# Attention bursts on eight cores: rows of maxima for eight heads at the end of a gap, both maxima of a burst in one VectorE instruction

## The chip, the cores and the metric

The kernel runs on the 8 cores of one Trainium2 chip. Each core takes 4 of the 32 images and shares nothing with the others. The metric is the device time of the slowest core in microseconds. Before the change it is 154.48 (median of 3 runs, 154.36 to 154.67).

## The reference

Each 256 x 256 image goes through three stages. The first is a Haar transform in three levels, whose bands are scaled by gates: a sigmoid for the approximation, a softmax over three logits for the bands of each level. The second is attention with 16 heads of 16 channels over 256 tokens, where the value matrix is the key matrix. The third is a feed-forward layer with ternary weights and clipped inputs, whose scale is one maximum over all of the tensor.

```
h = tok(x)                       # Haar, gates, inverse Haar
n = layernorm(h)
q, k = n @ Wq, n @ Wk            # v = k
h = h + softmax(q k^T * scale) v @ Wo + bo
xn = layernorm(layernorm(h), eps=0.001) * gamma + beta
h = layernorm(h) ... h + ffn(xn) # ternary weight, inputs clipped at 128/max|xn|
```

## The kernel before, in words

The first 44 us are a ramp: images are loaded, transformed on VectorE, and the projections and first scores of image 0 are made. Then `run(slot)` goes through the four images (slot `s` works on image `i = s`), and a tail of some 25 us finishes the last heads, the residual, the feed-forward layer and the output.

Within a slot TensorE goes through the 16 heads in pairs (`slot`, L1081). At every even `h` stands a **burst** (L990): for two heads the scores (`score`, L975, written transposed, keys by queries, for the exponentials), and for two heads that lie `LEAD` = 10 further the maxima pieces (`piece`, L956, queries by keys, from which only the row maximum is taken). The matmuls of a burst use 32 rows of the array each, so four of them run side by side. After a burst comes a **gap**, named here by its head (gap 0, 2, ... 14), in which the other work of this and the neighbouring images is dealt out: `values` (probabilities times values, L1009), projections of the next image (`project`, L918), transposes of the outputs by token (`tokens`), of attention (`heads_by_column`), of the next input and of the feed-forward input (`transposes`), and the output projection (`by_token`, L925). In slot 0, where there is no earlier image, filler matmuls (`wake`, L1040, counts in `WARM_SLOT`) stand in the gaps.

The path of a maximum is this. VectorE's `piece` (L741) reduces one bank `ps_m` of 512 columns to two columns of `negm`. A burst may not begin before the maxima of the pieces before it are done (`piece_free`, L946, `max_ok`), as the two banks are used again each time. `maxima_rows` (L939) transposes the maxima of four heads to four rows; ScalarE copies them to `mT` (`max_row`, L414); SyncE sends them by DMA into the free half of `qx` (`max_rows`, L293), where the score matmul subtracts them. `score_free` (L966) waits for this DMA (`mrow_in`) at every fourth head. The exponentials (L501) of two heads follow each burst on ScalarE, and its other work is dealt out after them in the order written in `slot` (L495). A burst also waits for the exponentials of the one before it.

All orders are written out by hand; each engine runs its own program in order, and semaphores (`wait_ge`) link them.

Of the kernel before, what the change touches and what calls it, by code (L numbers as in the profile page):

```python
# [56 lines left out]
WARM_SLOT = {0: 2, 6: 3, 10: 3, 12: 1, 14: 3}  # L57

def build(nc, x, gate_w, gate_b, attn_w, ffn_w, rows, out):  # L60
# [3 lines left out]
    with ctx:  # L64
# [36 lines left out]
        mT = sb("mT", [4, QUADS, T])  # L101
# [35 lines left out]
        ps_m = [pb(f"ps_m{b}") for b in range(2)]  # L137
# [142 lines left out]
        def quads_done(i, q):  # L280
            return QUADS * i + q + 1
# [11 lines left out]
        def max_rows(eng, i, q):  # L293

            eng.wait_ge(mT_ok, quads_done(i, q))
            odd = q % 2
            eng.dma_start(qx[D * (1 - odd):P:2 * D, i, q // 2, odd], mT[:, q]).then_inc(mrow_in[q], 16)
# [11 lines left out]
        def _(sp):  # L309
# [14 lines left out]
            def slot(t):  # L324
                max_rows(sp, t.img(0), 2)
                max_rows(sp, t.img(0), 3)
                if t.s == 0:
                    tokens_in(1, 0)
                if t.has(1):
                    max_rows(sp, t.img(1), 0)  # L330
                if t.s == 0:
                    tokens_in(1, 1)
                if t.has(1):
                    max_rows(sp, t.img(1), 1)
# [3 lines left out]
            max_rows(sp, 0, 0)  # L338
            max_rows(sp, 0, 1)
# [67 lines left out]
        def _(act):  # L407
# [6 lines left out]
            def max_row(i, q, ps):  # L414
                act.wait_ge(mT_ps, quads_done(i, q))
# [63 lines left out]
            def ramp():  # L479
# [11 lines left out]
                max_row(0, 0, ps_s[1])  # L491
                keys(0, 1)
                max_row(0, 1, ps_s[1])

            def slot(t):  # L495
                i = t.img(0)
                for h in range(H):
# [13 lines left out]
                    if h == 3:  # L511
                        max_row(i, 2, ps_c)
                        if t.s == 0:
                            gate_scale(1, 2)
                        if t.has(1):
                            queries(i + 1, 0, ps_a)
                    if h == 5:
                        if t.s == 0:
                            gate_scale(1, 1)
                        evac_oT(i, 0)  # L520
                        if t.s == 0:
                            gate_scale(1, 0)
                        if t.has(1) and t.has(-1):
                            keys(i + 1, 0)
                    if h == 7:
                        max_row(i, 3, ps_c)
# [4 lines left out]
                    if h == 9:  # L531
                        if t.has(1):
                            evac_oT(i, 1)
                            queries(i + 1, 1, ps_b)
                    if h == 11:
# [3 lines left out]
                        else:  # L539
                            max_row(i + 1, 0, ps_c)  # L540
# [766 lines left out]
```

## Time and profile before

| | us |
|---|---|
| median of 3 runs | 154.48 |
| profiled execution | 155.36 |
| span of the slowest core | 152.2 |
| TensorE busy | 124.6 (82%) |
| VectorE busy | 102.8 (68%) |
| ScalarE busy | 77.1 (51%) |

The profile is of one execution on the slowest core; the spans of all cores lie between 151.3 and 152.2 us. The span reaches from the first to the last instruction; 3.2 us lie around it. A row in order of time gives the start, the duration and the instruction, and in brackets the idle time before it and who ended it.

### The profile page before, as it was taken

The page shows a single profiled execution, that of the slowest core. Times are in us where ns is not written, and L with a number is a line of the kernel's source. Part 1 is how long each engine was busy: PE and PEld are TensorE (multiplying, and loading weights), DVE is VectorE, ACT ScalarE, POOL GpSimd, SP SyncE. Part 2 cuts the span into 40 slices and gives each one's busy share as a digit, 9 for nine tenths or more (in the row PEclk, how much of TensorE's full clock was granted, in tenths as well). Part 3 has the DMA queues.
Part 4 walks back from the last instruction along what each step waited for, and adds up shares of the span by engine and source line. Part 5 has one row for each costly group of instructions (what it writes and reads, how often), then busy time and mean ns, then how long its engine had stood idle before and what let it go on. Part 6 is the DMA issues. An engine that isn't in the chain of part 4 may idle for free.

```text
span 152.2 us, 3164 instructions; the slowest of 8 cores (151.3 to 152.2 us)
## 1 busy us (share of the span) xinstructions
PE 124.6 (82%) x1138; PEld 86.0 (57%) x1138; DVE 102.8 (68%) x287; ACT 77.1 (51%) x174; POOL 27.4 (18%) x44
## 2 busy tenths in 40 slices
PE   0001399779989999999989799999999789999891
PEld 0001378466757566567665475666556466577780
DVE  2597899898768544667785867576459653329893
ACT  3000410131627997658756776775885566822260
POOL 6000000400000399423100034400002600201000
PEclk9999999999999999999999999999999999999999
DMA  4989206000000000510000000000000000000007
GB/s 130 237 245 341 114 0 134 3 0 0 5 1 0 5 1 2 116 28 0 3 4 1 5 0 1 1 4 1 5 2 1 5 0 1 4 0 0 0 3 275
DMA packets 4046, 6.40 MB, mean 42 GB/s; under 512 B 512, under 2 KB 2624, under 8 KB 3904
## 3 DMA queue, kind: packets, MB, share of 16 engines
q1 hardware_dynamic: 3488, 5.95, 13.6%
q10 hardware_dynamic: 544, 0.26, 0.8%
q8 instruction: 9, 0.15, 0.4%
q14 instruction: 5, 0.04, 0.1%
HBM read 4.05 MB, written 1.05 MB: 34 GB/s over the span
## 4 chain that ended last, share of the span: by engine, by line
PE 67%; DVE 14%; DMA 9%; issue 4%; ACT 2%; POOL 1%; SPq 1%; DVEq 0%; ACTq 0%
PE ps_s L978 20%; PE ps_o L1020 11%; PE ps_b L921 7%; DMA gw<-gate_w 7%; DVE negm L749 5%; PE ps_b L1042 4%; PE ps_m L959 3%; PE ps_a L921 3%; DMA h<-img 2%; PE ps_m L1192 2%; PE ps_a L927 2%; DVE prob L599 2%; PE ps_o L1042 2%; PE ps_a L935 2%; PE ps_c L942 1%
## 5 line engine op out<-in xcount | busy, mean ns | idle before, releaser
L749 DVE TENSOR_REDUCE negm<-ps_m 128x2 f32<-128x512 f32 x60 | 38.6, 686 | 24.9 <-PE ps_m L959 23.2
L501 ACT ACTIVATE prob<-ps_s 128x512 f32<-128x512 f32 x60 | 32.6, 595 | 20.7 <-PE ps_s L978 19.6
L978 PE MATMUL ps_s<-qx,kx 32*128 32x256 f32 x240 | 34.0, 399 | 4.5 <-DVE negm L749 3.7
L959 PE MATMUL ps_m<-kp,qx 32*128 32x256 f32 x240 | 34.0, 400 | 1.2 <-ACT qx L409 1.2
L978 PEld LDWEIGHTS ps_s<-qx,kx 32*128 32x128 f32 x240 | 21.3, 184 | 13.3 <-issue 11.5
L959 PEld LDWEIGHTS ps_m<-kp,qx 32*128 32x128 f32 x240 | 20.6, 184 | 1.8 <-issue 1.0
L1020 PE MATMUL ps_o<-prob,vaug 128*32 128x256 f32 x256 | 17.1, 385 | 0.0
L1042 PE MATMUL ps_s<-w_attn,ident 128*128 128x256 f32 x42 | 12.2, 454 | 2.3 <-DVE gate L629 2.3
L1038 PE MATMUL ps_o<-gpart,blk 128*128 128x10 f32 x4 | 0.9, 288 | 14.7 <-DVE gpart L599 14.7
L1042 PEld LDWEIGHTS ps_s<-w_attn,ident 128*128 128x128 f32 x42 | 9.4, 231 | 4.5 <-issue 2.7
L921 PE MATMUL ps_b<-xnT,w_attn 128*128 128x256 f32 x44 | 11.9, 393 | 0.0
L1020 PEld LDWEIGHTS ps_o<-prob,vaug 128*32 128x32 f32 x256 | 6.7, 109 | 7.9 <-issue 4.8
L921 PEld LDWEIGHTS ps_b<-xnT,w_attn 128*128 128x128 f32 x44 | 7.6, 190 | 2.8 <-issue 2.1
L1038 PEld LDWEIGHTS ps_o<-gpart,blk 128*128 128x128 f32 x4 | 0.9, 252 | 14.7 <-issue 14.6
L599 DVE CUSTOM_DVE_ANT_0 prob<-coef,gw 128x48 f32<-128x48 f32 (+3 forms) x20 | 8.3, 470 | 0.6 <-DMA gw<-gate_w 0.5
L429 ACT ACTIVATE kx<-kp,parity 128x256 f32<-128x256 f32 x16 | 8.6, 589 | 0.0
L409 ACT ACTIVATE qx<-ps_b,parity 128x256 f32<-128x256 f32 x10 | 4.2, 471 | 7.7 <-PE ps_b L921 7.7
L367 POOL TENSOR_SCALAR rs<-mv 128x2 f32<-128x2 f32 x4 | 0.8, 192 | 40.5 <-DVE mv L781 40.5
L361 POOL TENSOR_TENSOR h<-h,w_rows 128x512 f32<-128x512 f32 x4 | 5.0, 1269 | 15.4 <-DVE xn L737 15.4
L441 ACT ACTIVATE gexp<-glog 128x10 f32<-128x10 f32 x2 | 0.4, 222 | 14.1 <-DVE glog L617 14.1
L409 ACT ACTIVATE oT<-ps_o 128x256 f32<-128x256 f32 x16 | 6.2, 386 | 2.3 <-PE ps_o L1020 2.3
L356 POOL TENSOR_SCALAR ve<-mv 128x2 f32<-128x2 f32 x4 | 0.9, 217 | 31.5 <-DVE mv L729 31.5
(169 smaller groups left out, 220.3 us busy)
## 6 DMA issues: line engine op xcount, KB each, us to landing
gw<-gate_w SPq DMA_DIRECT2D x1, 1152.0 KB, 10.1
img<-x SPq DMA_DIRECT2D x2, 512.0 KB, 8.0
out<-prob SPq DMA_DIRECT2D x4, 256.0 KB, 2.2
h<-img SPq DMA_DIRECT2D x6, 128.0 KB, 2.7
w_attn<-attn_w SPq DMA_DIRECT2D x1, 512.0 KB, 11.9
w_ffn<-ffn_w SPq DMA_DIRECT2D x1, 512.0 KB, 12.7
w_rows<-rows SPq DMA_DIRECT2D x1, 384.0 KB, 12.9
gw<-gate_w SPq DMA_DIRECT2D x1, 368.0 KB, 6.2
```

What stands on the lines that cost most here:

```text
L361: pool.tensor_tensor(h1[:, i], h1[:, i], bo_v, ALU.add).then_inc(bo_ok, 1)
L409: return act.activation(to, from_, ACT.Copy, scale=scale)
L429: last = act.activation(kx[:, i, f, odd], kp[:, i, f], ACT.Identity, bias=parity[:, 1 - odd:2 - odd], scale=parity[:, odd:odd + 1])
L501: act.activation(flat(prob[:, h % 8]), score_bank(H * i + h)[:], ACT.Exp, scale=SCALE).then_inc(exp_ok, 1)
L599: done = dve.tensor_tensor_reduce(out=junk[:, start:start + size], in0=data, in1=gw[:, start:start + size], scale=1.0, scalar=0.0, op0=ALU ...
L749: dve.tensor_reduce(negm[:, i % 2, half, :, n % HC], scores, AX.X, ALU.max, negate=True).then_inc(max_ok, 1)
L921: last = pe.matmul(ps[:, 0:T], w_attn[:, 1 - side, e, f * P:(f + 1) * P], xnT[:, i % 2, e], start=(e == 0), stop=(e == EC - 1))
L927: last = pe.matmul(ps[:, c * E:(c + 1) * E], tileT[:, e, c * P:(c + 1) * P], w[:, e], start=(e == 0), stop=(e == EC - 1))
L959: done = pe.matmul(piece_bank(g)[:, c * T:(c + 1) * T], qx[rows, i, half, odd, c * P:(c + 1) * P], kp[rows, i, half], start=True, stop=True)
L978: done = pe.matmul(score_bank(n)[:, c * T:(c + 1) * T], kx[rows, i, half, odd, c * P:(c + 1) * P], qx[rows, i, half, odd], start=True, sto ...
L1020: last = pe.matmul(ps_o[j * 2 * D:(j + 1) * 2 * D, 0:T], vaug[:, i, c, HC * (quad // 2) + 2 * j + quad % 2], prob[:, (4 * quad + j) % 8, c ...
L1042: pe.matmul(ps[:, first:first + E], ident[:], w_attn[:, 0, 0], start=True, stop=True)
```

## The change

- The 16 maxima of an image become two rows of work instead of four: `maxima_rows(i, f)` transposes the maxima of eight heads at once, `max_row` copies 8 x 256, and SyncE sends the two halves by one DMA each. The first eight heads of image 0 keep rows of four (`first_maxima_rows`).
- Both stand at the end of a gap: the second half of image `i` at gap 4, the first half of image `i + 1` at gap 12. They hold maxima of pieces of the burst that opens this same gap.
- `ps_m` is one tensor of two banks, and `pieces` reduces both in one instruction.
- The side work is dealt anew: one projection is cut in two halves (`project_part`, gaps 8 and 10), the first projection of the second half moves from gap 4 to gap 6, both halves of the output projection go to gap 14, and the fillers of slot 0 are 2, 1, 2, 3 at gaps 0, 6, 10, 14 instead of 2, 3, 3, 1, 3 at gaps 0, 6, 10, 12, 14. ScalarE's and VectorE's side work follows.

```diff
--- before.py
+++ after.py
@@ -54,7 +54,7 @@
 LAST_ORDER = (2, 0, 3, 1)
 WARM = (9, 8, 2)
 WARM_RAMP = (1, 1, 4, 1)
-WARM_SLOT = {0: 2, 6: 3, 10: 3, 12: 1, 14: 3}
+WARM_SLOT = {0: 2, 6: 1, 10: 2, 14: 3}
 
 
 def build(nc, x, gate_w, gate_b, attn_w, ffn_w, rows, out):
         negm = sb("negm", [P, 2, 2, QC, HC])
-        mT = sb("mT", [4, QUADS, T])
+        mT4 = sb("mT4", [4, 2, T])
         ps_s = [pb(f"ps_s{b}") for b in range(2)]
-        ps_m = [pb(f"ps_m{b}") for b in range(2)]
+        ps_mm = ctx.enter_context(nc.psum_tensor("ps_mm", [P, 2, 512], F32))
+        ps_m = [ps_mm[:, b] for b in range(2)]
...
+        def max_rows(eng, i, f):
+
+            eng.wait_ge(mT_ok, rows_done(i, f))
+            for odd in range(2):
+                eng.dma_start(qx[D * (1 - odd):P:2 * D, i, f, odd], mT[4 * odd:4 * odd + 4, f]
+                              ).then_inc(mrow_in[2 * f + odd], 16)
...
+            def max_row(i, f, ps):
+                act.wait_ge(mT_ps, rows_done(i, f))
                 if i >= 1:
-                    act.wait_ge(mrow_in[q], 16 * i)
-                copy(mT[:, q], ps[0:4, 0:T]).then_inc(mT_ok, 1)
+                    for odd in range(2):
+                        act.wait_ge(mrow_in[2 * f + odd], 16 * i)
+                copy(mT[:, f], ps[0:HC, 0:T]).then_inc(mT_ok, 1)
...
                     if h == 3:
-                        max_row(i, 2, ps_c)
                         if t.s == 0:
                             gate_scale(1, 2)
+                            gate_scale(1, 1)
                         if t.has(1):
                             queries(i + 1, 0, ps_a)
                     if h == 5:
-                        if t.s == 0:
-                            gate_scale(1, 1)
                         evac_oT(i, 0)
+                        max_row(i, 1, ps_c)
                         if t.s == 0:
                             gate_scale(1, 0)
                         if t.has(1) and t.has(-1):
                             keys(i + 1, 0)
...
+            def pieces(g):
+
+                n = g
+                i, half, _, _ = place(n)
+                dve.wait_ge(msc_ps, g + 2)
+                if i >= 2 and n % HC == 0:
+                    dve.wait_ge(mT_ps, rows_done(i - 2, half))
+                dve.tensor_reduce(negm[:, i % 2, half, :, n % HC:n % HC + 2].rearrange("p c n -> p n c"),
+                                  ps_mm[:].rearrange("p n (c t) -> p n c t", c=QC), AX.X, ALU.max, negate=True
+                                  ).then_inc(max_ok, 2)
...
                 i = t.img(0)
                 for h in range(H):
-                    if H * i + h + LEAD < H * NI:
-                        piece(H * i + h + LEAD)
+                    if h % 2 == 0 and H * i + h + LEAD < H * NI:
+                        pieces(H * i + h + LEAD)
...
                         if t.s == 1:
-                            ternary_rounded()
-                    if h == 7 and t.has(1) and t.has(-1):
-                        normalise(i - 1, 0, ps_b)
+                            normalised1(3)
+                    if h == 7 and t.has(1):
+                        plain(i + 1, 1, ps_b)
+                        if t.has(-1):
+                            normalise(i - 1, 0, ps_c)
...
+            def project_part(i, f, side, ps, e):
+                return pe.matmul(ps[:, 0:T], w_attn[:, 1 - side, e, f * P:(f + 1) * P], xnT[:, i % 2, e],
+                                 start=(e == 0), stop=(e == EC - 1))
...
+            def maxima_rows(i, f, ps):
+                pe.wait_ge(max_ok, H * i + HC * (f + 1))
+                for c in range(QC):
+                    last = pe.transpose(ps[0:HC, c * P:(c + 1) * P], negm[:, i % 2, f, c], ident[:])
                 last.then_inc(mT_ps, 1)
...
                     if h == 2:
-                        pe.wait_ge(mT_ok, quads_done(i, 1))
-                        if t.s == 1:
-                            pe.wait_ge(xnT_ok, 3)
-                        maxima_rows(i, 2, ps_c)
...
                             tokens(i - 1, 0, ps_b)
                     if h == 4:
                         values(i, 0)
+                        if not t.has(1):
+                            pe.wait_ge(v_ok, i + 1)
+                            tokens(i - 1, 1, ps_a)
+                        pe.wait_ge(mT_ok, rows_done(i, 0))
+                        if t.s == 1:
+                            pe.wait_ge(xnT_ok, i + 2)
+                        maxima_rows(i, 1, ps_c)
+                    if h == 6:
...
-                            pe.wait_ge(kp_ok, halves_done(i + 1, 1))
-                        project(i + 1, 1, 1, ps_b)
+                        pe.wait_ge(kp_ok, halves_done(i + 1, 1))
+                        project_part(i + 1, 1, 1, ps_b, 0)
                     if h == 10 and t.has(1):
-                        pe.wait_ge(beta_ok, 1)
-                        pe.wait_ge(mT_ok, quads_done(i, 3))
-                        maxima_rows(i + 1, 0, ps_c)
+                        project_part(i + 1, 1, 1, ps_b, 1).then_inc(q_ps, 1)
                         if t.has(-1):
...
+                            transposes(ps_c, z[:, (i - 2) % 2]).then_inc(zT_ps, 1)
+                        if t.s == 1:
+                            pe.wait_ge(xn_ok, 4)
...
                     if h == 12 and t.has(1):
                         values(i, 2)
-                        if t.has(-1):
-                            pe.wait_ge(attT_ok, i)
-                            by_token(ps_a, attT, wo, 0)
-                    if h == 14 and t.has(1):
-                        pe.wait_ge(mT_ok, quads_done(i + 1, 0))
-                        maxima_rows(i + 1, 1, ps_c)
-                        if t.has(-1):
-                            by_token(ps_a, attT, wo, 1).then_inc(proj_ps, 1)
+                        pe.wait_ge(beta_ok, 1)
...
+                        if t.has(-2):
+                            pe.wait_ge(zT_ok, i - 1)
+                        maxima_rows(i + 1, 0, ps_c)
+                    if h == 14 and t.has(1) and t.has(-1):
+                        pe.wait_ge(attT_ok, i)
+                        by_token(ps_a, attT, wo, 0)
+                        by_token(ps_a, attT, wo, 1).then_inc(proj_ps, 1)
...
```

The first place is TensorE in slot 2, from the values of gap 4 to the end of gap 6 (`ps_s` is the bank of scores, `ps_m` or `ps_mm` of the pieces). Before:

```order
L1020 MATMUL ps_o<-prob,vaug 32x256 x8
L921 MATMUL ps_b<-xnT,w_attn 128x256 x2
L978 MATMUL ps_s<-qx,kx 128x256 x2
L959 MATMUL ps_m<-kp,qx 128x256 x2
L978 MATMUL ps_s<-qx,kx 128x256 x2
L959 MATMUL ps_m<-kp,qx 128x256 x2
L942 MATMUL ps_c<-ident,negm 4x128 x2
L1028 MATMUL ps_b<-ident,oT 128x128 x4
L1028 MATMUL ps_a<-ident,oT 128x128 x4
```

After the change:

```order
L1046 MATMUL ps_o<-prob,vaug 32x256 x8
L969 MATMUL ps_c<-ident,negm 8x128 x2
L1004 MATMUL ps_s<-qx,kx 128x256 x2
L985 MATMUL ps_mm<-kp,qx 128x256 x2
L1004 MATMUL ps_s<-qx,kx 128x256 x2
L985 MATMUL ps_mm<-kp,qx 128x256 x2
L938 MATMUL ps_b<-xnT,w_attn 128x256 x2
L1054 MATMUL ps_c<-ident,oT 128x128 x4
L1054 MATMUL ps_a<-ident,oT 128x128 x4
```

The projection has gone from gap 4 to gap 6, and the row of maxima from the start of gap 6 to the end of gap 4.

The second place is TensorE in slot 2 from the values of gap 12 through gap 14. Before:

```order
L1020 MATMUL ps_o<-prob,vaug 32x256 x8
L927 MATMUL ps_a<-w_ffn,attT 128x256 x2
L978 MATMUL ps_s<-qx,kx 128x256 x2
L959 MATMUL ps_m<-kp,qx 128x256 x2
L978 MATMUL ps_s<-qx,kx 128x256 x2
L959 MATMUL ps_m<-kp,qx 128x256 x2
L942 MATMUL ps_c<-ident,negm 4x128 x2
L927 MATMUL ps_a<-w_ffn,attT 128x256 x2
```

After the change:

```order
L1046 MATMUL ps_o<-prob,vaug 32x256 x8
L969 MATMUL ps_c<-ident,negm 8x128 x2
L1004 MATMUL ps_s<-qx,kx 128x256 x2
L985 MATMUL ps_mm<-kp,qx 128x256 x2
L1004 MATMUL ps_s<-qx,kx 128x256 x2
L985 MATMUL ps_mm<-kp,qx 128x256 x2
L948 MATMUL ps_a<-w_ffn,attT 128x256 x4
```

The output projection (from `w_ffn` and `attT`) stands whole in gap 14, and a row of eight stands behind the values of gap 12.

The third place is ScalarE in slot 0 from the exponentials of heads 4 and 5 on (`coef` is gate scaling, `mT` the copy of a maxima row, `oT` of an output). Before:

```order
L501 ACTIVATE prob<-ps_s 128x512 x2
L409 ACTIVATE coef<-coef,gate 128x64 x3
L409 ACTIVATE oT<-ps_o 128x256
L409 ACTIVATE coef<-coef,gate 128x256 x3
L501 ACTIVATE prob<-ps_s 128x512 x2
L409 ACTIVATE mT<-ps_c 4x256
```

After the change:

```order
L511 ACTIVATE prob<-ps_s 128x512 x2
L414 ACTIVATE oT<-ps_o 128x256
L414 ACTIVATE mT<-ps_c 8x256
L414 ACTIVATE coef<-coef,gate 128x256 x3
L511 ACTIVATE prob<-ps_s 128x512 x2
L439 ACTIVATE kx<-kp,parity 128x256 x2
```

The copy of the maxima row now stands between the exponentials of burst 4 and the last gate scaling.

## Rows read from the trace of the kernel before

**Rows 1.** The page: TensorE's busy time, and its granted clock over 40 slices.
```profile
PE 124.6 (82%) x1138; PEld 86.0 (57%) x1138; DVE 102.8 (68%) x287; ACT 77.1 (51%) x174; POOL 27.4 (18%) x44
...
PEclk9999999999999999999999999999999999999999
```

**Rows 2.** TensorE in order of time (start, duration, both us): bursts that open a stretch.
```profile
44.13 0.48 PE L978 MATMUL ps_s<-qx,kx 32*128 32x256 f32 x2 [0.62 <-DVE negm L749]
...
67.16 0.48 PE L978 MATMUL ps_s<-qx,kx 32*128 32x256 f32 x2
...
90.96 0.48 PE L978 MATMUL ps_s<-qx,kx 32*128 32x256 f32 x2
...
114.38 0.48 PE L978 MATMUL ps_s<-qx,kx 32*128 32x256 f32 x2 [0.36 <-DVE negm L749]
...
122.56 1.13 PE L978 MATMUL ps_s<-qx,kx 32*128 32x256 f32 x8
...
124.95 0.48 PE L978 MATMUL ps_s<-qx,kx 32*128 32x256 f32 x2 [0.51 <-ACT prob L501]
```

**Rows 3.** TensorE in order of time: three gaps of image 2.
```profile
95.09 1.03 PE L921 MATMUL ps_b<-xnT,w_attn 128*128 128x256 f32 x4
95.96 1.03 PE L921 MATMUL ps_a<-xnT,w_attn 128*128 128x256 f32 x4
96.91 0.48 PE L978 MATMUL ps_s<-qx,kx 32*128 32x256 f32 x2
...
97.99 1.07 PE L1020 MATMUL ps_o<-prob,vaug 128*32 128x256 f32 x16
98.99 1.13 PE L921 MATMUL ps_b<-xnT,w_attn 128*128 128x256 f32 x4
100.05 0.48 PE L978 MATMUL ps_s<-qx,kx 32*128 32x256 f32 x2
...
101.13 0.38 PE L942 MATMUL ps_c<-ident,negm 128*4 128x128 f32 x2
101.34 0.60 PE L1028 MATMUL ps_b<-ident,oT 128*128 128x128 f32 x4
101.78 0.60 PE L1028 MATMUL ps_a<-ident,oT 128*128 128x128 f32 x4
102.73 0.48 PE L978 MATMUL ps_s<-qx,kx 32*128 32x256 f32 x2 [0.35 <-DVE negm L749]
```

**Rows 4.** VectorE: the maxima as a group of lines, then rows in order of time.
```profile
L749 DVE TENSOR_REDUCE negm<-ps_m 128x2 f32<-128x512 f32 x60 | 38.6, 686 | 24.9 <-PE ps_m L959 23.2 <-PE ps_s L959 1.5
...
90.73 0.68 DVE L769 TENSOR_TENSOR h<-ps_a,h 128x512 f32<-128x512 f32 x1
...
92.39 1.26 DVE L749 TENSOR_REDUCE negm<-ps_m 128x2 f32<-128x512 f32 x2
...
101.30 1.29 DVE L749 TENSOR_REDUCE negm<-ps_m 128x2 f32<-128x512 f32 x2
...
143.83 0.29 DVE L888 TENSOR_REDUCE fs<-ps_o 128x1 f32<-128x128 f32 x1 [0.58 <-PE ps_o L1246]
```

**Rows 5.** TensorE and ScalarE in order of time: a maxima row with its copy, a gate scaling.
```profile
43.13 0.38 PE L942 MATMUL ps_s<-ident,negm 128*4 128x128 f32 x2
...
43.55 0.37 ACT L409 ACTIVATE mT<-ps_s 4x256 f32<-4x256 f32 x1 [3.15 <-PE ps_s L942]
...
53.02 1.30 ACT L409 ACTIVATE coef<-coef,gate 128x256 f32<-128x256 f32 x3
54.21 1.08 ACT L501 ACTIVATE prob<-ps_s 128x512 f32<-128x512 f32 x2
```

**Rows 6.** DMAs: issues of the masks' rows; then of the page, KB and us to landing.
```profile
L297 SPq DMA_DIRECT2D qx<-mT x16: 497/497/642, 39.4 to 125.1; - x16
...
out<-prob SPq DMA_DIRECT2D x4, 256.0 KB, 2.2
h<-img SPq DMA_DIRECT2D x6, 128.0 KB, 2.7
```

More of the change, by code:

```diff
@@ L324, in slot @@
             def slot(t):
-                max_rows(sp, t.img(0), 2)
-                max_rows(sp, t.img(0), 3)
+                max_rows(sp, t.img(0), 1)
                 if t.s == 0:
                     tokens_in(1, 0)
+                    tokens_in(1, 1)
                 if t.has(1):
                     max_rows(sp, t.img(1), 0)
-                if t.s == 0:
-                    tokens_in(1, 1)
-                if t.has(1):
-                    max_rows(sp, t.img(1), 1)
             for i in range(GI):
                 tokens_in(0, i)
-            max_rows(sp, 0, 0)
-            max_rows(sp, 0, 1)
+            for q in range(2):
+                first_rows(sp, q)
             run(slot)
@@ L530, in slot @@
                             evac_attT(i - 1)
[L531 to L534, printed above, removed]
+                    if h == 9 and t.has(1):
+                        evac_oT(i, 1)
                     if h == 11:
@@ L745, in piece @@
                 dve.wait_ge(msc_ps, g + 1)
-                if i >= 2 and g % 4 == 0:
-                    dve.wait_ge(mT_ps, quads_done(i - 2, n % H // 4))
+                if i >= 2 and g % HC == 0:
+                    dve.wait_ge(mT_ps, rows_done(i - 2, half))
                 scores = piece_bank(g)[:].rearrange("p (c t) -> p c t", c=QC)
@@ L835, in slot @@
                     if h == 5:
-                        if t.has(1):
-                            plain(i + 1, 1, ps_b)
-                        else:
+                        if not t.has(1):
                             normalise(i - 1, 1, ps_a)
@@ L937, in keys_by_token, with first_maxima_rows @@
                 last.then_inc(v_ps, 1)
-            def maxima_rows(i, q, ps):
-                pe.wait_ge(max_ok, H * i + 4 * (q + 1))
+            def first_maxima_rows(q, ps):
+                pe.wait_ge(max_ok, 4 * (q + 1))
                 for c in range(QC):
-                    last = pe.transpose(ps[0:4, c * P:(c + 1) * P], negm[:, i % 2, q // 2, c, 4 * (q % 2):4 * (q % 2) + 4],
-                                        ident[:])
+                    last = pe.transpose(ps[0:4, c * P:(c + 1) * P], negm[:, 0, 0, c, 4 * q:4 * q + 4], ident[:])
+                last.then_inc(mT_ps, 1)
+            def maxima_rows(i, f, ps):
+                pe.wait_ge(max_ok, H * i + HC * (f + 1))
+                for c in range(QC):
+                    last = pe.transpose(ps[0:HC, c * P:(c + 1) * P], negm[:, i % 2, f, c], ident[:])
                 last.then_inc(mT_ps, 1)
@@ new lines, in slot @@
+                        maxima_rows(i + 1, 0, ps_c)
[3 more added lines that the diff above has]
+                        by_token(ps_a, attT, wo, 1).then_inc(proj_ps, 1)
+                    if h in WARM_SLOT and t.s == 0:
+                        if h == 0:
+                            pe.wait_ge(kp_ok, halves_done(0, 1))
+                            pe.wait_ge(qx_ok, halves_done(0, 1))
+                        else:
+                            pe.wait_ge(qx_ok, halves_done(1, 0))
+                        wake(WARM_SLOT[h], ps_a if h else ps_b)
```

79 lines of the change are left out of this document (33 added, 46 removed).

## The prediction, made before the changed kernel had run

> **What bounds the kernel now.** I read the page first: TensorE is busy for 82% of the span, at the full granted clock throughout [rows 1]. Then I took TensorE's rows in order of time. The middle of the program is a chain of bursts (a burst is the scores of two heads and the maxima pieces of two heads to come), and all the rest stands in the gaps between them. The bursts that open images 0 to 3 start at 44.13, 67.16, 90.96 and 114.38 us, and the one that opens the second half of image 3 at 124.95 [rows 2]. So images 0, 1 and 2 take 23.03, 23.80 and 23.42 us of eight gaps each, and the first four gaps of image 3 take 10.57.
>
> In image 2 two kinds of gap are seen [rows 3]. From 100.05 TensorE has 1.08 us of burst, 0.21 for a row of maxima and twice 0.44 for four transposes, and then idles 0.35 us until VectorE lets the next burst go at 102.73. That gap lasts 2.68, and its length is VectorE's: the two maxima start 1.25 after the burst's start, take 1.29 together, and the burst follows 0.14 later [rows 3, 4]. From 96.91 there is burst, values (1.00) and a projection (1.06), with no idle time: that gap lasts 3.14 and is TensorE's own. The change must win either by a lower floor under the first kind, or by less work in the second.
>
> **Unit costs**, all from [rows 3]: burst 1.08; values 1.00; a projection of four records 0.87 when another follows, 0.95 when a burst follows (0.08 for the burst's start), and 0.11 more behind values (98.99 to 100.05 is 1.06). I charge the 0.11 behind a burst too, since no row has a projection directly there; charging nothing is the other bound. Four transposes 0.44. Half a projection, or one filler matmul, 0.43. A row of maxima 0.21.
>
> **One instruction for both maxima.** A maximum over 512 elements takes 0.686, over 128 it takes 0.29 [rows 4]: 1.03 ns an element, so 1024 elements take 1.22. The pair takes 1.29 now, since the two overlap by 0.08. Waiting for both pieces costs nothing: the last records of the four heads run side by side. I take 1.22; the bounds are 1.37 (twice 0.686) and 1.07 (1024 elements at 1.03 ns would already be 1.06). The floor falls from 2.68 to 2.61. The Trainium skill, "VectorE: DVE Perf Modes", in its section on the TRN2 errata, puts a float32 add of N elements at (N + 151) / 0.96 ns, so 0.157 us of fixed cost; its 0.691 for 512 elements agrees with the row's 0.686. By that rule each joint maximum saves 0.157 rather than 0.07, and the time would be some 1.3 us below mine; the pair's row, with its overlap, says otherwise.
>
> **Rows of maxima at the end of a gap.** Four small pairs of transposes an image become two; 16 rows in all become 9. But each of the new ones waits for the maxima of its own gap, so it stands behind the floor: 2.61 + 0.21 + 0.08 = 2.90. Behind it wait the next burst, ScalarE's copy and, behind that, SyncE's two DMAs.
>
> **The eight gaps**, by the head at which they begin.
> Gap 2, two projections, no row: 1.08 + 0.11 + 0.87 + 0.95 = 3.01.
> Gap 4, values and row: 2.90 (it has 2.37 of TensorE work).
> Gap 6, projection and eight transposes: 1.08 + 0.11 + 0.87 + 0.44 + 0.44 + 0.08 = 3.02.
> Gap 8, values and half a projection: 1.08 + 1.00 + 0.11 + 0.43 + 0.08 = 2.70.
> Gap 10, half a projection and eight transposes: 2.58, so the floor, 2.61.
> Gap 12, values and row: 2.90.
> Gap 14, both halves of the output projection: 3.01.
> Gap 0 of image 1: values and eight transposes, 1.08 + 1.00 + 0.05 + 0.44 + 0.44 + 0.08 = 3.09 (0.05 is an estimate, half of a projection's start behind values). Of images 2 and 3 VectorE sets it: the output projection now ends 2.93 after the start of gap 14, the residual follows about 0.1 later (an estimate; in the profile nothing waits there, 90.73 is right behind the maxima), and it and the statistics take 92.39 - 90.73 = 1.66 [rows 4]. The next maxima thus start at 4.69, 1.68 after their burst instead of 1.25, and the gap is 1.68 + 1.22 + 0.14 = 3.04. What was hidden behind the maxima of gap 14 is late here.
>
> Image 0 has fillers instead of the transposes, and four fewer (8 for 12). That saves nothing by itself: gaps 0, 10 and 14 have at most 2.56 of work and end at the floor, 2.61 each. Gap 8 has the weight's mean besides (0.21 by a maxima row): 2.91. Gap 6 is ScalarE's: its copy of the maxima ends at 3.40 after burst 4, the last gate scaling follows and holds it 1.19 (53.02 to 54.21), then come two exponentials, 1.08 [rows 5], and 0.14: 3.32 + 1.19 + 1.08 + 0.14 = 5.73, so gap 6 is 5.73 - 2.90 = 2.83.
>
> **Sums.** Image 0: 2.61 + 3.01 + 2.90 + 2.83 + 2.91 + 2.61 + 2.90 + 2.61 = 22.38, against 23.03: -0.65. Image 1: 3.09 + 20.15 = 23.24, against 23.80: -0.56. Image 2: 3.04 + 20.15 = 23.19, against 23.42: -0.23. Image 3 to its second half: 3.04 + 2.61 + 2.90 + 2.60 (below) = 11.15, against 10.57: +0.58, since there the gaps were short and now have the residual and a late row. Ramp and tail keep their instructions: 0. Together -0.86. The profiled execution took 155.36 with a span of 152.2; I put the change on the median of 154.48: 153.6.
>
> **The masks' DMA, the open term.** A row of maxima is used two gaps after it is made. From burst 4: maxima end at 2.47, row begins 2.61, copy starts 0.42 later (43.13 to 43.55) and takes 0.37 [rows 5], DMA issued at 3.43. With a landing time L and 0.07 to wake TensorE, burst 8 can go at 3.50 + L. It is wanted at 2.90 + 2.83 = 5.73 in image 0, at 5.92 in images 1 and 2, and at 2.90 + 2.39 = 5.29 in image 3 (2.39 is ScalarE's bound there now, 122.56 to 124.95). The first half of the next image has the same path from burst 12, wanted at 5.51 in image 0 and 5.91 in images 1 and 2. The trace has no landing for these 4 KB transfers: their issue takes 0.50, the first starts at 39.4 and had landed by 44.13, so L is between 0.5 and 4.7 [rows 2, 6]. Nearest rows: 256 KB out, 2.2; 128 KB of image rows from tile to tile, 2.7 [rows 6]. Their middle is 2.5, but both carry over 30 times the bytes. With next to no payload I take 2.0, which makes gap 6 of image 3 5.50 - 2.90 = 2.60 and costs nothing elsewhere. The Trainium skill, "DMA: Bandwidth & Descriptors", section "Anatomy of one DMA", gives a fixed 2.0 us or so (for the path from GpSimd), most of it the receipt of the write; no row here shows that. Taken as the whole landing it leaves the sum as it is; taken behind the issue it gives the time of the first rival, 155.2.
>
> **Rivals.**
> 1. The masks land late (slower). From L = 2.0 on, image 3 and image 0's gap 14 pay at once, image 0's gap 6 from 2.23, four more places from 2.42. At L = 2.3 this is 0.66 and nearly all is gone; at 2.5 it is 0.50 + 0.49 + 0.27 + 0.34 = 1.60, and the time 155.2. It decides from 2.36 on. For it: the transfers from one tile to another take 2.7. Against: they carry 128 KB. 0.16.
> 2. The row at a gap's end costs more than 0.29, as TensorE starts cold from a wait and its burst after it: at 0.11 more for each of seven, 0.77, and the time is 154.4, no change. 0.12.
> 3. The joint maximum over two banks is no cheaper than two, 1.37: fifteen gaps hang on VectorE (five, three, four and three of the images), so 15 x 0.15 = 2.25, and the time is 155.9. No row reads two banks. 0.03.
> 4. TensorE's clock falls, as fillers go and idle time comes at the end of gaps. The page's row has full clock in all slices, with gaps of 0.35 idle and more [rows 1, 3]. A gap with 2.4 of work would last 4.8; two such, 157.4. The Trainium skill, "TensorE: Matmul & The Clock Gate", section on the PE-mode transpose, says that transposes don't count as busy for the clock in the way matmuls do, which speaks for this rival, as gaps 6 and 10 are mostly transposes; the trace so far, with the same transposes at full clock, doesn't bear it out. 0.03.
>
> **Chances and range.** Forecast 0.66 (its own range 152.9 to 154.1: no 0.11 behind bursts gives 0.6 less, and a faster floor 0.1 to 0.2 less; a residual, or the masks, a little later gives 0.5 more). Less than 0.2%, 0.31 us, is no change. Faster 0.66: the forecast. Same 0.14: rival 2, and 0.02 of rival 1 with an L near 2.4. Slower 0.20: the rest. The range, 152.9 to 155.2, takes in rival 2 and rival 1 up to L = 2.5.
>
> **What would show it.** The joint maximum at 1.22 and gaps between burst starts of 2.61, 2.90, 3.01 in the places above; idle time before the rows of maxima, released by VectorE; in gap 0 of images 2 and 3 the maxima about 0.43 later behind the residual. Wrong: bursts 8 and 0 released by a DMA or by the copy of the masks, in images 0 to 2; maxima over 1.29; a gap 6 of image 0 far from 2.83; a granted clock under 1.00 between 44 and 125 us.

## The result and the profile after

The changed kernel takes 160.3 us (median of 4 runs, 160.09 to 160.37) against 154.57 before (4 runs, 154.36 to 154.79). The ratio is 1.0353 with an interval of 1.0321 to 1.0385. The prediction was 153.6 with a range of 152.9 to 155.2: the sign was wrong, and the time lies outside the range. All medians here leave out executions in which one die ran at a clearly lower granted clock than the other.

The page of the changed kernel, with the rows that answer to [rows 1] and to the VectorE group of [rows 4], the group of the scores, and the chain that ended last:

```profile
PE 123.0 (78%) x1116; PEld 84.4 (53%) x1116; DVE 101.0 (64%) x260; ACT 75.3 (48%) x167; POOL 27.4 (17%) x44
...
PEclk9999999999999999999999999999999999999999
...
PE 58%; DVE 18%; DMA 9%; issue 8%; ACT 5%; DVEq 1%; POOL 1%; SPq 1%
...
L765 DVE TENSOR_REDUCE negm<-ps_mm 128x4 f32<-128x1024 f32 x27 | 33.0, 1223 | 30.8 <-PE ps_mm L985 26.6
...
L1004 PE MATMUL ps_s<-qx,kx 32*128 32x256 f32 x240 | 34.0, 397 | 8.0 <-DVE negm L765 3.1
```

TensorE has 1.6 us less to do, the clock is full in every slice, and the joint maximum takes the 1.22 us that were expected. The span is 158.2 us, 6.0 more. VectorE (101.0) and ScalarE (75.3) are busy for less than before as well, so the loss is idle time.

TensorE in order of time, the bursts that open images 0 to 3 and the second half of image 3, as in [rows 2]:

```profile
44.35 0.48 PE L1004 MATMUL ps_s<-qx,kx 32*128 32x256 f32 x2 [0.62 <-DVE negm L755]
...
69.02 0.48 PE L1004 MATMUL ps_s<-qx,kx 32*128 32x256 f32 x2 [0.38 <-issue]
...
93.99 0.48 PE L1004 MATMUL ps_s<-qx,kx 32*128 32x256 f32 x2
...
119.12 0.48 PE L1004 MATMUL ps_s<-qx,kx 32*128 32x256 f32 x2
...
130.94 0.48 PE L1004 MATMUL ps_s<-qx,kx 32*128 32x256 f32 x2 [0.67 <-ACT prob L511]
```

The three images take 24.67, 24.97 and 25.13 us, and the four gaps of image 3 take 11.82: 86.59 together, where before had 80.82. These 5.77 us are nearly the whole loss; the ramp has the other 0.2 of the 6.0. Below, the **stretch** is this time, from the first burst of image 0 to the one at 130.94 or its counterpart.

Image 2, gap by gap (distance from burst start to burst start):

| gap | 0 | 2 | 4 | 6 | 8 | 10 | 12 | 14 | sum |
|---|---|---|---|---|---|---|---|---|---|
| predicted | 3.04 | 3.01 | 2.90 | 3.02 | 2.70 | 2.61 | 2.90 | 3.01 | 23.19 |
| measured | 3.45 | 3.02 | 3.28 | 3.10 | 3.02 | 3.02 | 3.15 | 3.09 | 25.13 |

The gaps that TensorE's own work fills (2, 6, 14) came out within 0.08. Every gap in which a burst follows VectorE's maxima is 0.25 to 0.41 too long. A gap at the floor shows where this time lies. VectorE and TensorE in order of time, with the row of maxima of gap 4 of image 0 ahead of it:

```profile
51.73 1.23 DVE L765 TENSOR_REDUCE negm<-ps_mm 128x4 f32<-128x1024 f32 x1 [0.88 <-PE ps_mm L985]
...
53.10 0.38 PE L969 MATMUL ps_c<-ident,negm 128*8 128x128 f32 x2 [0.57 <-DVE negm L765]
...
53.55 0.48 PE L1004 MATMUL ps_s<-qx,kx 32*128 32x256 f32 x2
...
59.83 0.48 PE L1004 MATMUL ps_s<-qx,kx 32*128 32x256 f32 x2
...
61.16 1.23 DVE L765 TENSOR_REDUCE negm<-ps_mm 128x4 f32<-128x1024 f32 x1 [1.78 <-PE ps_mm L985]
...
62.85 0.48 PE L1004 MATMUL ps_s<-qx,kx 32*128 32x256 f32 x2 [0.38 <-ACT qx L414]
```

The maximum starts 1.33 after its burst (59.83 to 61.16), not 1.25. It ends at 62.39, and the next burst starts 0.46 later; before it was 0.14. The row of maxima waits for the same kind of maximum and follows after 0.14 (52.96 to 53.10). So VectorE's signal is not late; something stands between it and a burst. The bracket names `qx`, but the part of `qx` that this burst waits for was made from 51.0 to 51.8; the one named ends at 62.77 and belongs to a later burst. The trace also holds TensorE's wait instructions. Ahead of this burst they start at 62.43 (0.04 after the maximum's end), 62.53, 62.64 and 62.74, and the burst's first weight load starts at 62.82: what stands between the maximum and the burst is these four. From row to burst it is 0.45 where 0.29 were expected (0.21 and 0.08).

### The profile page after: what moved, and what is told of

Read it like the earlier page. It is cut to its first block, busy times and chain, and to the rows that moved or that the text cites. A ratio compares the mean times of both kernels' runs of the same rounds, so it can differ in the third digit from the quotient of the medians.

```text
span 158.2 us, 3085 instructions; the slowest of 8 cores (156.7 to 158.2 us)
## 1 busy us (share of the span) xinstructions
PE 123.0 (78%) x1116; PEld 84.4 (53%) x1116; DVE 101.0 (64%) x260; ACT 75.3 (48%) x167; POOL 27.4 (17%) x44
## 4 chain that ended last, share of the span: by engine, by line
PE 58%; DVE 18%; DMA 9%; issue 8%; ACT 5%; DVEq 1%; POOL 1%; SPq 1%
PE ps_s L1004 19%; DVE negm L765 8%; DMA gw<-gate_w 6%; PE ps_o L1046 5%; PE ps_b L938 4%; PE ps_mm L985 3%; PE ps_a L938 3%; ACT qx L414 3%; PE ps_a L948 2%; DMA h<-img 2%; PE ps_mm L1215 2%; DVE prob L605 2%; PE ps_c L969 2%; PE ps_o L1068 2%; PE ps_a L931 1%
## 5 line engine op out<-in xcount | busy, mean ns | idle before, releaser
L765 DVE TENSOR_REDUCE negm<-ps_mm 128x4 f32<-128x1024 f32 x27 | 33.0, 1223 | 30.8 <-PE ps_mm L985 26.6
L985 PE MATMUL ps_mm<-kp,qx 32*128 32x256 f32 x240 | 34.0, 400 | 1.2 <-ACT qx L414 1.2
L1004 PEld LDWEIGHTS ps_s<-qx,kx 32*128 32x128 f32 x240 | 22.4, 184 | 16.5 <-issue 14.7
L985 PEld LDWEIGHTS ps_mm<-kp,qx 32*128 32x128 f32 x240 | 20.6, 184 | 1.8 <-issue 1.0
L1068 PE MATMUL ps_s<-w_attn,ident 128*128 128x256 f32 x42 | 11.7, 434 | 3.1 <-DVE gate L635 2.3
L1068 PEld LDWEIGHTS ps_s<-w_attn,ident 128*128 128x128 f32 x42 | 8.9, 220 | 5.3 <-issue 2.7
L938 PE MATMUL ps_b<-xnT,w_attn 128*128 128x256 f32 x32 | 8.8, 398 | 0.0
L938 PEld LDWEIGHTS ps_b<-xnT,w_attn 128*128 128x128 f32 x32 | 5.6, 189 | 2.5 <-issue 1.7
L270 POOL TENSOR_TENSOR sd<-coef 128x32 f32<-128x32 f32 (+2 forms) x3 | 2.0, 661 | 22.8 <-ACT coef L414 22.7
```

What stands on the lines that cost most here:

```text
L765: dve.tensor_reduce(negm[:, i % 2, half, :, n % HC:n % HC + 2].rearrange("p c n -> p n c"), ps_mm[:].rearrange("p n (c t) -> p n c t", c=Q ...
L938: last = pe.matmul(ps[:, 0:T], w_attn[:, 1 - side, e, f * P:(f + 1) * P], xnT[:, i % 2, e], start=(e == 0), stop=(e == EC - 1))
L985: done = pe.matmul(piece_bank(g)[:, c * T:(c + 1) * T], qx[rows, i, half, odd, c * P:(c + 1) * P], kp[rows, i, half], start=True, stop=True)
L1004: done = pe.matmul(score_bank(n)[:, c * T:(c + 1) * T], kx[rows, i, half, odd, c * P:(c + 1) * P], qx[rows, i, half, odd], start=True, sto ...
L1068: pe.matmul(ps[:, first:first + E], ident[:], w_attn[:, 0, 0], start=True, stop=True)
```

## The theory

Here is what stands ahead of two kinds of burst in the changed kernel, in the order of execution, with `|` between instructions (`max`: maxima done, `kp`, `qx`, `kx`: keys and queries, `exp`: exponentials, `mr`: the masks' DMA; the last entry is on the matmul):

```
max15 | kp3,qx3 | qx3,kp3 | max16,exp6 | exp5
qx3 | max17,kp3 | kp3,exp8 | qx3,exp7 | max18,mr216 | kx2
```

The kernel before has the same lists. `max15` comes from `piece_free(g)` and `max16` from `piece_free(g + 1)`, for the two maxima of the burst before. With two VectorE instructions the first count is there some 0.6 us early; TensorE works off the list while the second maximum still runs and blocks only at the last `max`, with one instruction behind it. The joint instruction raises the count by 2 at its end. Now TensorE blocks at the first `max`, and four more instructions stand behind it (three wait instructions and the first matmul). I call this theory **W** (the waits). At first I took the number of waits behind the blocking one for what costs time; the experiments turned that into the number of instructions.

Rivals: **J**, the joint instruction itself (or a signal that adds 2) releases TensorE late; **R**, the rows of maxima and the side work where they now stand are too dear; **F**, TensorE's waits cost time everywhere, also where nothing blocks.

## Experiments

**1. One wait for the maxima.**

```diff
-                elif g >= LEAD:
+                elif g >= LEAD and g % 2:
                     pe.wait_ge(max_ok, g - 1)
```

> The changed kernel, but a burst waits for the maxima once, with its last wait, instead of twice with three waits behind the first. Theory W (TensorE's sequencer works off the waits behind a blocking one only after it is released, about 0.11 us each; three stand behind it now, 0.46 - 0.14 = 0.32): the burst follows the joint maximum by 0.14 again, gaps of 3.02 fall to 2.70, the time to about 156.8. Rival J (the joint instruction, or its increment by two, reaches TensorE late): gaps stay at 3.02, the time at 160.3.

155.63 us, ratio to before 1.0047 (1.0025 to 1.0068). This one condition gives back 4.7 of the 5.7 us. VectorE and TensorE in order of time, a gap at the floor:

```profile
60.23 1.23 DVE L765 TENSOR_REDUCE negm<-ps_mm 128x4 f32<-128x1024 f32 x1 [1.63 <-PE ps_mm L985]
...
61.60 0.48 PE L1004 MATMUL ps_s<-qx,kx 32*128 32x256 f32 x2
```

The burst follows after 0.14 again (61.46 to 61.60), and the floor is 2.70 to 2.73. The joint instruction is still there, so J has lost its ground. The time came out 1.2 us better than expected.

**2. The kernel before, both waits for the later maximum.** The converse: VectorE keeps two instructions, and nothing else of the change is made.

```diff
                 elif g >= LEAD:
-                    pe.wait_ge(max_ok, g - 1)
+                    pe.wait_ge(max_ok, g // 2 * 2)
```

> The kernel before, but the first piece of a burst waits for both earlier maxima, so that three waits stand behind the blocking one. Its maxima stay two instructions. Theory W: the 15 gaps that hang on VectorE go from 2.68 to 3.00, the time to about 159.3. Rival J: no change, 154.5. Rival R (the place of the rows and the dealing of side work cost the time): no change, 154.5.

159.69 us (three runs, 159.35 to 160.48), ratio 1.0325 (1.0253 to 1.0396). The kernel before becomes about as slow as the changed one by a wait for something that it waits for anyway, a few instructions later. The same two engines:

```profile
61.66 1.29 DVE L749 TENSOR_REDUCE negm<-ps_m 128x2 f32<-128x512 f32 x2 [1.96 <-PE ps_m L959]
...
63.41 0.48 PE L978 MATMUL ps_s<-qx,kx 32*128 32x256 f32 x2 [0.25 <-issue]
```

From 62.95 to 63.41 it is 0.46, as in the changed kernel, with two separate maxima. J and R are out as causes of the main loss. A part of this core's time has another cause. Its first gap of image 0 lasts 4.16, as the mean granted clock from 43.5 to 47.8 us is 0.60: behind 0.94 us of idle time the matmuls of 256 columns in TensorE's first burst take up to 0.70, against 0.38 to 0.48 at full clock. The other seven cores have 2.98 in this gap, and stretches of 85.2 to 85.35 against this core's 86.36. So what the waits cost here is 4.4 to 4.5 us.

**3. The changed kernel with two maxima.**

```diff
-                    if h % 2 == 0 and H * i + h + LEAD < H * NI:
-                        pieces(H * i + h + LEAD)
+                    if H * i + h + LEAD < H * NI:
+                        piece(H * i + h + LEAD)
```

> The changed kernel with two maxima instructions of 128x512 for each burst instead of the joint one; all else as changed. Theory W: the first of the two waits passes early, the burst follows the second maximum by 0.14, gaps of 3.02 become 2.68, the time about 156.8, the same as with one wait at the end. Rival J: also about 156.8. Rival R: stays near 160.3.

155.58 us, ratio 1.0055 (1.0032 to 1.0077): the same gain as experiment 1, by the other way to it. The floor is 2.65 to 2.70. The pair takes 1.29 and starts 1.25 after its burst (58.26 to 59.51), so joining the maxima saves 0.06 of work and gives 0.08 back by starting later.

**4. The changed kernel without waits that are already covered by others.** `piece_free` and `score_free` wait for keys, queries and exponentials only where something new is to be waited for.

```diff
-                pe.wait_ge(kp_ok, halves_done(i, half))
-                pe.wait_ge(qx_ok, halves_done(i, half))
+                if g < LEAD or g % HC == 0:
+                    pe.wait_ge(kp_ok, halves_done(i, half))
+                    pe.wait_ge(qx_ok, halves_done(i, half))
...
-                elif g >= LEAD:
+                elif g >= LEAD and g % 2:
                     pe.wait_ge(max_ok, g - 1)
...
-                if n % 4 == 0:
+                if n % HC == 0:
                     pe.wait_ge(kx_ok, halves_done(i, half))
+                if n % 4 == 0:
                     pe.wait_ge(mrow_in[n % H // 4], 16 * (i + 1))
                 if n >= FOURS + 4:
-                    pe.wait_ge(exp_ok, n - 3)
+                    if n % 4 == 3:
+                        pe.wait_ge(exp_ok, n - 3)
-                elif 2 <= n < FOURS + 2:
+                elif 2 <= n < FOURS + 2 and n % 2:
                     pe.wait_ge(exp_ok, n - 1)
```

> The changed kernel without the waits of a burst that an earlier or later wait contains (key, query and exponential waits), and with the maxima waited for once, last. Theory W: gaps of 3.02 fall to 2.70, and the bursts behind a row of maxima follow it by 0.30 instead of 0.45 to 0.58, seven times: about 155.5. Rival J: about 159. Rival R: 160 less what the rows' own waits cost, over 159.

155.1 us, ratio 1.001 (0.9983 to 1.0036). Wait instructions on TensorE fall from 195 to 110 (168 in experiment 1), and the stretch from 82.21 in experiment 1 to 81.55. The gain is at the rows of maxima. TensorE in order of time, here and then in the changed kernel:

```profile
76.09 0.38 PE L969 MATMUL ps_c<-ident,negm 128*8 128x128 f32 x2 [0.61 <-DVE negm L765]
76.39 0.48 PE L1007 MATMUL ps_s<-qx,kx 32*128 32x256 f32 x2
```

```profile
77.99 0.38 PE L969 MATMUL ps_c<-ident,negm 128*8 128x128 f32 x2 [0.59 <-DVE negm L765]
78.59 0.48 PE L1004 MATMUL ps_s<-qx,kx 32*128 32x256 f32 x2 [0.22 <-issue]
```

Row to burst is 0.30 or 0.31 in all seven places now, near the 0.29 of the prediction. It was 0.45 to 0.60 in six of them; the seventh, in image 3, where the burst has no pieces to wait for, had 0.31 already.

**5. The kernel before without covered waits**, by the same edit.

> The kernel before, without the waits that another wait contains; the maxima are waited for once, last. Theory W: before, the last wait of a burst was the blocking one, nothing stood behind it, so nothing is gained: 154.6 to 154.9, the same. Rival F (every wait costs TensorE's time, blocking or not): six waits a burst fewer in 28 bursts, 3 us or more faster.

154.15 us, ratio 0.9974 (0.9952 to 0.9996). The stretch is 80.81 against 80.82: F is wrong, wait instructions that nothing blocks cost nothing that can be seen there. The ratio is a little under 1, and no gap of the trace accounts for that.

**6. One wait for the maxima, ahead of the others.** It was meant to have four waits behind the blocking one.

```diff
+                if g >= LEAD and g % 2 == 0:
+                    pe.wait_ge(max_ok, g)
                 pe.wait_ge(kp_ok, halves_done(i, half))
                 pe.wait_ge(qx_ok, halves_done(i, half))
                 if 4 <= g < LEAD:
                     pe.wait_ge(max_ok, g - 3)
-                elif g >= LEAD:
-                    pe.wait_ge(max_ok, g - 1)
```

> The changed kernel with one wait for the maxima a burst, placed ahead of the four waits for keys and queries. Theory W (what counts is how many waits stand behind the blocking one, 0.107 us each, fulfilled or not): four stand behind it, the burst follows the joint maximum by 0.14 + 4 x 0.107 = 0.57, gaps of 3.02 (three behind) become 3.13, the time about 161.5. Rival N (it is the second wait for the maxima, or the number of waits for them, that costs): as with one wait at the end, 155.6.

157.63 us, ratio 1.0197 (1.0166 to 1.0228), between both expectations. Floor gaps alternate between 2.76 to 2.80 and 2.98 to 3.01:

```profile
60.21 1.23 DVE L765 TENSOR_REDUCE negm<-ps_mm 128x4 f32<-128x1024 f32 x1 [1.63 <-PE ps_mm L985]
...
61.86 0.48 PE L1004 MATMUL ps_s<-qx,kx 32*128 32x256 f32 x2 [0.37 <-ACT qx L414]
...
81.57 1.23 DVE L765 TENSOR_REDUCE negm<-ps_mm 128x4 f32<-128x1024 f32 x1 [0.89 <-PE ps_mm L985]
...
83.00 0.48 PE L1004 MATMUL ps_s<-qx,kx 32*128 32x256 f32 x2
```

The one is released after 0.42 (61.44 to 61.86), the other after 0.20 (82.80 to 83.00). The built program says why: the order of the source is not kept in the pairs.

```
qx3,kp3 | kp3,max16 | qx3,exp6 | exp5
kp3,max18 | qx3,exp8 | kp3,exp7 | qx3,mr216 | kx2
```

The first kind has two instructions behind the wait for the maxima, the second four. Theory W in its first form, a count of waits, fell here. Theory **G** took its place: each instruction behind the blocking one costs about 0.1 us.

**7. The output projection in two gaps again**, on top of experiment 4: `by_token(0)` stands in gap 12 as before the change, ahead of the row, and its input is copied earlier on ScalarE.

```diff
                         values(i, 2)
+                        if t.has(-1):
+                            pe.wait_ge(attT_ok, i)
+                            by_token(ps_a, attT, wo, 0)
...
                     if h == 14 and t.has(1) and t.has(-1):
-                        pe.wait_ge(attT_ok, i)
-                        by_token(ps_a, attT, wo, 0)
                         by_token(ps_a, attT, wo, 1).then_inc(proj_ps, 1)
```

> The changed kernel with lean waits, and the first half of the output projection back at gap 12, with ScalarE's copy for it moved ahead of the queries at gap 10. Theory: gap 12 grows by 0.3, gap 14 shrinks by 0.3 to the floor of 2.71, and gap 0 of images 2 and 3, now 3.12 behind the residual, falls to about 2.85: together 0.5 less than lean waits alone, about 154.6. If the residual is not what holds gap 0: no change.

154.34 us, ratio 0.9984 (0.9962 to 1.0005). Gaps 12, 14 and 0 of image 2 to image 3 are 3.36, 2.71 and 2.78, against 3.01, 3.00 and 3.12 in experiment 4: the residual is hidden behind the maxima again, and the stretch falls by 0.60 to 80.95. So much R was right about: this place of the output projection costs 0.60.

**8. Two maxima on top of experiment 7**, with the edit of experiment 3.

> The same as the kernel with lean waits and the split output projection, but with two maxima instructions a burst. The joint instruction starts 0.08 later, as it waits for both pieces, and is 0.07 shorter; with two, the floor is 2.67 instead of 2.71, in some 15 gaps: 0.5 less, about 154.2. If the joint one were worth its 0.07: 1 us more.

153.93 us, ratio 0.9962 (0.9943 to 0.9981); the stretch is 80.53. Where the waits are placed well, the joint maximum is 0.4 us slower than the pair in the stretch. The whole times, taken side by side, don't tell these two kernels apart.

**9. More instructions behind the blocking wait**, on top of experiment 1: waits that are long fulfilled, repeated.

```diff
                 elif g >= LEAD and g % 2:
                     pe.wait_ge(max_ok, g - 1)
+                    for _ in range(3):
+                        pe.wait_ge(kp_ok, halves_done(i, half))
+                        pe.wait_ge(qx_ok, halves_done(i, half))
```

> The changed kernel with one wait for the maxima and six more waits for keys and queries that are long fulfilled, which the built program packs so that six or seven wait instructions stand behind the one that holds the maxima. Theory G (the corrected W: what counts is how many wait instructions stand behind the blocking one, two waits each, about 0.10 us an instruction; 1 gave 0.15, 2 gave 0.22, 4 gave 0.43 to 0.46 from the joint maximum to the burst): 0.67 and 0.77, so gaps of 3.22 and 3.32 where the changed kernel has 3.02, and the time about 165. Rival N (the second wait for the maxima costs, not the waits behind): 155.6, with gaps of 2.70.

167.57 us, ratio 1.0831 (1.0788 to 1.0874). Six instructions stand behind the wait for the maxima in one kind of burst and seven in the other:

```profile
60.44 1.23 DVE L765 TENSOR_REDUCE negm<-ps_mm 128x4 f32<-128x1024 f32 x1 [1.87 <-PE ps_mm L988]
...
63.66 1.23 DVE L765 TENSOR_REDUCE negm<-ps_mm 128x4 f32<-128x1024 f32 x1 [1.90 <-PE ps_mm L988]
```

```profile
62.33 0.48 PE L1007 MATMUL ps_s<-qx,kx 32*128 32x256 f32 x2 [0.23 <-issue]
...
65.67 0.48 PE L1007 MATMUL ps_s<-qx,kx 32*128 32x256 f32 x2 [0.70 <-ACT qx L414]
```

Releases of 0.66 (61.67 to 62.33) and 0.78 (64.89 to 65.67), and floor gaps of 3.23 and 3.34, where G said 3.22 and 3.32. A burst waits for the maxima only once here, so it is not a second wait for them that costs. The whole time is 2.5 us above what I expected from G, but G accounts for most of it: a floor of 3.23 or 3.34 is longer than the work of the gaps that TensorE filled. Ten such gaps rose from 2.91 to 3.10 in experiment 1 to 3.19 to 3.43, by 3.6 us together, and the two floors alone give 3.2. In the profiled core the first gap of image 0 lasts 4.16 at a mean granted clock of 0.60 from 44.5 to 48.8 us, behind 1.26 us of idle time; six of the other cores have 3.19 to 3.28 there. So this run doesn't show that F begins to hold.

**10. Nothing behind the blocking wait**, on top of experiment 8. The wait that is written first lands on the matmul itself.

```diff
-                elif g >= LEAD and g % 2:
-                    pe.wait_ge(max_ok, g - 1)
...
+                if more:
+                    pe.wait_ge(max_ok, g)
                 for m in heads:
                     score_free(m)
```

> Lean waits, split output projection, two maxima instructions, and the wait for the maxima written first in a burst, which the built program puts on the burst's first matmul itself, so that nothing stands behind it. Theory G: the burst follows the second maximum by about 0.05 to 0.08 instead of 0.14, the floor of 2.68 becomes 2.60, in some twelve gaps: 0.9 less than the same with one wait instruction behind it, about 153.1. If 0.14 is the signal's own way from VectorE: 154.0, no change.

153.42 us, ratio 0.9922 (0.9897 to 0.9947), the lowest time of this study, below the kernel before and the changed one. VectorE and TensorE in order of time:

```profile
60.27 1.29 DVE L755 TENSOR_REDUCE negm<-ps_mm 128x2 f32<-128x512 f32 x2 [1.52 <-PE ps_mm L984]
...
61.61 0.48 PE L1005 MATMUL ps_s<-qx,kx 32*128 32x256 f32 x2
```

The burst starts 0.05 after the maximum's end, the floor is 2.59, and the stretch is 79.78, 0.75 less than in experiment 8. TensorE's own work nearly fills this gap too; at 113.71, behind 0.39 us of idle time, the release is 0.06. The time lies between the two expectations; from experiment 8 the ratio to before falls by 0.0040, or 0.6 us.

**11. The same on the kernel before**, on top of experiment 5.

> The kernel before with lean waits and the wait for the maxima on the burst's first matmul; rows, side work and maxima as before. Theory G: floors of 2.68 become 2.60 in 15 gaps: 1 us less than lean waits alone, about 153.2, or at least half of it. If 0.14 is the signal's own way: 154.2.

153.77 us, ratio 0.9935 (0.9912 to 0.9957), with a floor of 2.59 and a stretch of 80.09. Nine gaps have a release of 0.05 or 0.06, not the fifteen expected: gaps 6, 10, 12 and 14 of image 0 and gap 14 of image 1 stay at 2.68 to 2.71, as TensorE is never idle in them. The gain is near that of experiment 10, without anything of the change. Rows of eight and the side work as dealt in experiment 10 are worth 0.3 us of the stretch beside it (80.09 against 79.78; 80.81 in experiment 5 against 80.53 in experiment 8), and the two ratios overlap.

**What the experiments give together**, from the end of the maximum to the start of the burst:

| instructions behind the blocking wait | 0 | 1 | 2 | 4 | 6 | 7 |
|---|---|---|---|---|---|---|
| us | 0.05 | 0.14 | 0.20 | 0.42 to 0.46 | 0.66 | 0.78 |
| kernel or experiment | 10, 11 | before, 1 | 6 | after, 2, 6 | 9 | 9 |

## Why the prediction was wrong, step by step

The predicted stretch was 80.82 - 0.86 = 79.96. Experiment 4 has 81.55, the changed kernel 86.59. So the miss of 6.63 falls into 5.04 for the waits in front of bursts and 1.59 for steps that stay wrong when these waits are mended.

- **"The burst follows 0.14 later"** is the step that failed. I read 0.14 from the kernel before and carried it over as a property of a wait. It was the price of one instruction behind the last wait, and it held only because another `max` wait had been fulfilled early by the first of two maxima. The text of `piece_free` is not in the diff, but the change alters when its two waits are met. Compared gap by gap with experiment 4, the changed kernel is 0.28 to 0.32 longer in eleven gaps (ten that end at the maxima, and gap 6 of image 0), 3.33 together; the seven gaps with a row are 1.19 longer, and 0.52 is spread over the others. Experiment 1 gives back 4.38 of the stretch, and experiment 2 makes the kernel before pay 4.4 to 4.5.
- **"Waiting for both pieces costs nothing"** was wrong in size: the joint maximum starts 0.08 to 0.14 later after its burst than the first of a pair (1.33 and 1.36 in the changed kernel and experiment 4, 1.22 or 1.25 in most gaps of experiments 3, 8 and 10). That eats the 0.07 that joining saves. In experiment 4 the floor is 2.70 to 2.73, not 2.61. The fifteen gaps that rival 3 counts for VectorE are 0.09 to 0.17 longer there than predicted, 1.72 together; the masks' DMA (below) gives 0.21 back.
- **The row at a gap's end**, 0.21 and 0.08 behind it: the sum is right with few waits (0.30 in experiment 4), and 0.16 to 0.31 short in six places with the changed kernel's. Rival 2 named the place and a price of 0.11, but as a cold start of TensorE; what it was is the list of waits, worked off behind the row. Experiments 1 and 4 differ by 0.66 in the stretch, near the 0.77 of that rival. Some rows have 0.45 and others 0.58 to 0.60 ahead of the same number of instructions. In the trace the wait instructions behind a row mostly stand 0.11 apart in both kinds, but in the longer ones there is one hole more, as from 103.17 (the row's start) to 103.32, or from 78.12 to 78.37. What makes it stays open.
- **The joint maximum, 1.22**: right, 1.223 on the page. Rival 3 is false. The Trainium skill, "VectorE: DVE Perf Modes", section on the TRN2 errata, puts a float32 add of N elements at (N + 151) / 0.96 ns. Carried over to the maximum of 1024 elements, as an estimate, that is 1224 ns, and the trace agrees with 1223. The 0.157 us of fixed cost are nonetheless not what a joint instruction saves, as the pair of experiment 3 takes 1.29 and not twice 0.69.
- **Gaps of TensorE's own work**: right, as experiment 4 shows. Gap 2 (3.01 predicted) has 3.00 three times, gaps 6 and 14 (3.02 and 3.01) have 3.00 or 3.01, and gap 0 of image 1 (3.09) has 3.10. The changed kernel itself is a poor test, with 3.01 to 3.13: its floor with the late release, 1.33 + 1.22 + 0.47 = 3.02, happens to be as long as this work.
- **Gap 6 of image 0**: 2.83 predicted as ScalarE's, 2.88 in experiment 4 and released by the exponentials. The changed kernel has 3.18.
- **The residual in gap 0** of images 2 and 3: the mechanism was right, but 3.04 is 0.41 too short, most of it by the release. VectorE in order of time in the changed kernel, with the burst that follows:

```profile
94.09 0.69 DVE L786 TENSOR_TENSOR h<-ps_a,h 128x512 f32<-128x512 f32 x1 [0.56 <-PE ps_a L948]
94.82 0.75 DVE L792 BATCH_NORM_STATS2 bn<-h 128x6 f32<-128x256 f32 x2
95.61 0.25 DVE L798 BATCH_NORM_AGGREGATE mv<-bn 128x2 f32<-128x6 f32 x2
95.77 1.19 DVE L765 TENSOR_REDUCE negm<-ps_mm 128x4 f32<-128x1024 f32 x1
```

```profile
97.44 0.48 PE L1004 MATMUL ps_s<-qx,kx 32*128 32x256 f32 x2 [0.71 <-DVE negm L765]
```

The maxima start 1.78 after the burst at 93.99 (1.68 predicted), and the release takes 0.48 (0.14 predicted). Experiment 7 takes this gap back to 2.78.
- **The masks' DMA**: 2.0 was too long. In image 3 the copy of the masks and the exponentials after it are these rows of ScalarE:

```profile
128.66 0.37 ACT L414 ACTIVATE mT<-ps_c 8x256 f32<-8x256 f32 x1 [0.52 <-PE ps_c L969]
129.71 1.09 ACT L511 ACTIVATE prob<-ps_s 128x512 f32<-128x512 f32 x2 [0.68 <-PE ps_s L1004]
```

The copy ends at 129.03, and the burst at 130.94 was released by the exponentials, which end at 130.80. So issue and landing together fit into 130.94 - 0.07 - 129.03 = 1.84. The trace's semaphore records are narrower: the issue starts at 129.06, and the last update from this DMA comes at 130.67, so L is 1.6. The gap is 2.39, ScalarE's bound, and not 2.60. Rival 1 is false. The Trainium skill, "DMA: Bandwidth & Descriptors", section "Anatomy of one DMA", gives about 2.0 us of fixed cost for the path from GpSimd. These transfers, issued by SyncE, take 1.6, and here the trace decides.
- **The clock**: rival 4 is false; the mean granted clock of the cores is 0.996 to 1.0, and no slice of the page is lower.

The chance for slower (0.20) stood on rivals 1, 3 and 4, and all three are false. Rival 2, whose place was a real one, stood under "the same". I had given the joint instruction only one way to lose, its own length, and had not asked which waits the first of the two maxima used to fulfil.

## What to carry to other kernels

When two instructions become one, look for every wait that the first of them used to fulfil early, on every engine, and for what the built program has behind that wait; the diff shows neither. Put the wait that comes true last on the instruction that it holds back, and drop the waits that others cover: here that is worth 0.6 to 0.8% on a tuned kernel, as much with the change as without it. A release time read from a trace belongs to the list of waits in front of that instruction and must not be carried over to a changed one.

## What was not expected of the hardware

Each wait instruction on TensorE behind the one that blocks costs 0.10 us, even when it is fulfilled (0.05 with none behind, 0.78 with seven). The trace shows it directly, as these instructions start 0.11 apart. Where TensorE still has work queued, no cost is seen: 123 wait instructions in experiment 5 against 208 before leave the stretch at 80.81 and 80.82.
